# Second cross attention: one unit in 14 turned by TensorE instead of two, and one ScalarE copy of the queries instead of two

## The diff under test

Unit 4 of each pair is now turned by a DMA transpose, like its neighbours; only unit 11 stays with TensorE and VectorE. SyncE's program runs `transpose(i, s)` for every unit that is not in `TURNED`, so it now has 13 a pair. In slot 4 that transpose stands ahead of `load_P(i, 1)`; it waits for the unit's probabilities and, as for units 5 and 6, for the values of the previous pair's last group (`pv_ready`), whose buffer it takes. The waits for bank 7 that named unit 4 are replaced. ScalarE keeps a quarter of the queries of both batches with one instruction.

```diff
--- before.py
+++ after.py
@@ -1915,8 +1915,8 @@
     NG = len(GROUP_UNITS)
     VALUES = {s: (g, s - UPS - GROUP_UNITS[g][0]) for g in range(NG) for s in (u + UPS for u in GROUP_UNITS[g])}
     EVACUATE = {max(GROUP_UNITS[g]) + UPS: g for g in range(NG)}
-    TURNED = (GA, UPS + GA)
-    ROUNDS = {GA: (GA + 2, GA + 6, GA + 7), UPS + GA: (NU - 1, NU, NU + 1)}
+    TURNED = (UPS + GA,)
+    ROUNDS = {UPS + GA: (NU - 1, NU, NU + 1)}
     NR = 3
     TURN_AT = {slot: (u, r) for u in TURNED for r, slot in enumerate(ROUNDS[u])}
     H_SLOT = [0, 1, 2, 0, 3, 1, 2, 0, 1, 2, 0, 3, 1, 2]
@@ -2235,16 +2235,10 @@
                     pe.wait_ge(turn_kept[u], this(i, r, NR))
                 else:
                     pe.wait_ge(h2_ready, this(i, NL * (u + 1), NL * NU))
-                if u == TURNED[0] and r == 0:
-                    pe.wait_ge(turn_kept[TURNED[1]], last(i, NR, NR))
-                    if not end:
-                        pe.wait_ge(q_kept, q_count(i + 1, NB - 1))
-                if u == TURNED[0] and r == 1 and not first:
-                    pe.wait_ge(t.r_ready, this(i - 1))
-                if u == TURNED[1] and r == 0:
-                    pe.wait_ge(turn_kept[TURNED[0]], this(i, NR, NR))
-                    if not first:
-                        pe.wait_ge(t.logits_kept, this(i - 1))
+                if r == 0 and first:
+                    pe.wait_ge(q_kept, q_count(i + 1, NB - 1))
+                elif r == 0:
+                    pe.wait_ge(t.logits_kept, this(i - 1))
                 for j in range(KT // NR):
                     for x in range(2):
                         kt = r * (KT // NR) + j
@@ -2274,16 +2268,19 @@
                     c = PROJECT[s]
 
                     if not first:
-                        pe.wait_ge(turn_kept[TURNED[1]], last(i, NR, NR))
+                        pe.wait_ge(turn_kept[TURNED[0]], last(i, NR, NR))
                     pe.wait_ge(q_kept, q_count(i + 1, c - 1))
                     project(i + 1, c)
                 if s in OUTPUT and not first:
                     if s == min(OUTPUT):
-                        pe.wait_ge(turn_kept[TURNED[0]], this(i, 1, NR))
+                        if end:
+                            pe.wait_ge(turn_kept[TURNED[0]], last(i, NR, NR))
+                        else:
+                            pe.wait_ge(q_kept, q_count(i + 1, NB - 1))
                     outputs(i - 1, OUTPUT[s])
                 if s == STORE and not first:
 
-                    pe.wait_ge(turn_kept[TURNED[0]], this(i, NR, NR))
+                    pe.wait_ge(t.r_ready, this(i - 1))
                     t.tensor_transpose(pe, i - 1, 0, psum[:, 7, 128:256])
                 at = turn_at(i, s)
                 if at and (s >= UPS - 1 or not first):
@@ -2395,10 +2392,10 @@
             def epilogue():
                 i = PAIRS - 1
                 inverse(i, NU - 1)
-                keep_turned(i, TURNED[1], 0)
+                keep_turned(i, TURNED[0], 0)
                 low_part(i, NU - 1)
-                keep_turned(i, TURNED[1], 1)
-                keep_turned(i, TURNED[1], 2)
+                keep_turned(i, TURNED[0], 1)
+                keep_turned(i, TURNED[0], 2)
                 residual(i)
                 t.vector_normalise(dve, i, 0)
                 t.vector_logits(dve, i, 0, psum[:, 7, 0:E])
@@ -2432,11 +2429,9 @@
 
                     act.wait_ge(q_lo_ready, last(i, 2, 2))
                 act.wait_ge(q_ready, q_count(i, c))
-                for b in range(2):
-                    done = nc.scalar.activation(
-                        q_full[:, b, :, c * HB:(c + 1) * HB].rearrange("p s h -> p h s"),
-                        psum[:, bank, 0:HB * 2 * S].rearrange("p (h b s) -> p h b s", h=HB, b=2)[:, :, b, :],
-                        ACT.Copy, scale=1.0 / Q_UNIT)
+                done = nc.scalar.activation(
+                    q_full[:, :, :, c * HB:(c + 1) * HB].rearrange("p b s h -> p h b s"),
+                    psum[:, bank, 0:HB * 2 * S].rearrange("p (h b s) -> p h b s", h=HB, b=2), ACT.Copy, scale=1.0 / Q_UNIT)
                 done.then_inc(q_kept, 1)
 
             def exponentials(i, s):
```

## What the kernel has to compute

```python
q = (xn @ w_q).reshape(B, SQ, NUM_HEADS, DIM_HEAD)
kv = context @ w_kv
k, v = jnp.split(kv, 2, axis=-1)
...
scores = jnp.einsum('bqhd,bkhd->bhqk', q * SCALE, k)
attn = jax.nn.softmax(scores, axis=-1)
out = jnp.einsum('bhqk,bkhd->bqhd', attn, v).reshape(B, SQ, INNER)
out = out @ w_out + b_out
return out * jnp.tanh(gate[0])
```

## The kernel as it stood

| what | before |
|---|---|
| time, median of 3 | 1923.11 us (1921.07 to 1924.34) |
| the profiled execution | 1922.08 us, span 1920.4 us |
| busy, share of the span | PE 87%, DVE 82%, ACT 66%, POOL 48% |
| the phase of the change | 16 pairs, each 67.2 us between 900 and 1300 us |
| granted TensorE clock in the middle of the phase | 1.00 |
| DMA engines' busy share there | 0.87 to 0.90 |
| VectorE copy of a turned round (L2351) | 0.692 us each, six a pair |
| last matmul of the values in slot 6 (L2228), the same pair as in rows 2 below | starts at 1009.71 us |
| ScalarE copies of a quarter of the queries (L2436) | 0.560 us each, 0.92 us for two |
| load of `ctxP` (L2029), issue to landing | 4.3 us |

### One profiled run, no edit

How to read it: one execution, slowest core, us unless ns; L and a number is a source line. 1 busy time by engine, 2 the same in 40 slices (tenths; PEclk the granted TensorE clock), 3 DMA queues, 4 the chain that set the end, 5 groups by cost and what they waited for, 6 DMA issues and landing times. The chain is left out here.

```text
span 1920.4 us, 34799 instructions
## 1 busy us (share of the span) xinstructions
PE 1676.0 (87%) x10393; PEld 1019.1 (53%) x10393; DVE 1582.6 (82%) x2949; ACT 1266.6 (66%) x2096; POOL 923.8 (48%) x721
## 2 busy tenths in 40 slices
PE   4887996889957589999999999999999999994997
PEld 2554665777732245445544544554554455453886
DVE  4985785877757699999999999999999999985887
ACT  2441332877722688878887887888788788864553
POOL 4640111363322774656657565565656657421333
PEclk9987998799977699999999999999999999997998
DMA  5202884211100399888898988988898898983231
GB/s 194 85 0 83 327 332 179 86 39 48 39 33 0 85 194 197 182 179 195 180 192 183 191 185 176 200 180 188 182 192 187 173 205 175 180 153 118 46 77 31
DMA packets 632267, 281.86 MB, mean 147 GB/s; under 512 B 601852, under 2 KB 606236, under 8 KB 631452
## 3 DMA queue, kind: packets, MB, share of 16 engines
q1 hardware_dynamic: 632204, 281.10, 63.1%
HBM read 129.02 MB, written 1.05 MB: 68 GB/s over the span
## 5 line engine op out<-in xcount | busy, mean ns | idle before, releaser
L2345 DVE SCALAR_TENSOR_TENSOR xa_h<-xa_psum,xa_rinv,xa_h 128x500 f16<-128x500 f32 x672 | 452.7, 729 | 0.9 <-ACT xa_h L2464 0.7
L2464 ACT ACTIVATE xa_h<-xa_psum,xa_rinv 128x1000 f16<-128x1000 f32 x448 | 370.6, 880 | 51.4 <-DVE xa_rinv L2336 51.1
L2448 ACT ACTIVATE xa_psum<-xa_psum,xa_bias,unscale_s 128x1500 f32<-128x1500 f32 x224 | 352.4, 1573 | 7.5
L2201 PE MATMUL xa_psum<-xa_c_hi,xa_q_hi 128*128 128x500 f16 x672 | 258.0, 384 | 56.5 <-DVE xa_h L2345 54.0
L2325 DVE TENSOR_REDUCE xa_psum<-xa_psum 128x1 f32<-128x1000 f32 x224 | 269.3, 1202 | 11.6 <-PE xa_psum L2203 11.5
L2226 PE MATMUL xa_psum<-xa_prT,xa_n_hi 128*128 128x512 f16 (+1 forms) x768 | 271.0, 353 | 3.4 <-issue 1.6
L2227 PE MATMUL xa_psum<-xa_prT,xa_n_hi 128*128 128x512 f16 (+1 forms) x768 | 270.9, 353 | 0.0
L2228 PE MATMUL xa_psum<-xa_prT,xa_n_lo 128*128 128x512 f16 (+1 forms) x768 | 270.8, 353 | 0.0
L2202 PE MATMUL xa_psum<-xa_c_lo,xa_q_hi 128*128 128x500 f16 x672 | 253.3, 377 | 0.0
L2203 PE MATMUL xa_psum<-xa_c_hi,xa_q_lo 128*128 128x500 f16 x672 | 253.1, 377 | 0.0
L2108 POOL TENSOR_SCALAR xa_ctxT<-xa_ctxT,scales 128x1500 f32<-128x1500 f32 x31 | 128.0, 4128 | 174.4 <-DMA xa_ctxT<-in_ctxT 174.0
(11 more groups left out here) (327 smaller groups left out, 3669.6 us busy)
## 6 DMA issues: line engine op xcount, KB each, us to landing
ctxN<-in_ctxP SPq DMA_DIRECT2D x16, 1536.0 KB, 9.4
xa_ctxP<-in_ctxP SPq DMA_DIRECT2D x32, 768.0 KB, 4.3
ctxT<-in_ctxT SPq DMA_DIRECT2D x16, 1500.0 KB, 6.3
xa_ctxT<-in_ctxT SPq DMA_DIRECT2D x32, 750.0 KB, 4.8
moe_spread<-weight_rows SPq DMA_DIRECT2D x16, 1024.0 KB, 8.4
xa_prT<-xa_h SPq DMA_TRANSPOSE x192, 5.5
up<-in_F_up SPq DMA_DIRECT2D x1, 2048.0 KB, 7.9
down<-in_F_down SPq DMA_DIRECT2D x1, 2048.0 KB, 12.0
```

Of the source, the lines that this page charges most:

```text
L2201: nc.tensor.matmul(out, qh, c_hi[:, b, a:z], start=True, stop=False)
L2345: nc.vector.scalar_tensor_tensor(low, psum[:, bank + a:bank + z, 0:W], rinv[:, s % 2, :], high, ALU.mult, ALU.subtract).then_inc(h2_ready, 1)
L2448: nc.scalar.activation(psum[:, bank:bank + 3, 0:W], psum[:, bank:bank + 3, 0:W], ACT.Exp, bias=bias[:, s % 2, :], scale=k.unscale_s[:, :], ...
L2464: nc.scalar.activation(h[:, H_SLOT[s], 0, a * W:z * W].rearrange("p (a c) -> p a c", c=W), psum[:, bank + a:bank + z, 0:W], ACT.Identity, ...
```

## Timing with the edit

Change in run time: +0.64%.

The changed kernel takes 1935.2 us (median of 5, 1932.05 to 1937.49), the kernel before 1923.11 us (1918.41 to 1924.41); the ratio is 1.0064, interval 1.0052 to 1.0076. The profiled execution has a span of 1931.6 us (1920.4 before).

What follows compares the result with a forecast made beforehand. VectorE, end to end with ScalarE's exponential, was taken to bound the changed phase. Some 21 us gain against 22 to 36 us stall made it 1 to 15 us slower: likeliest 1929 us, range 1912 to 1942.

Steps and rivals of the forecast that it cites:

- The stall: VectorE's residual waits for the late gated row: 1.5 to 2.4 us idle per pair from the second, 22 to 36 us.
- The gain: Copies of turned rounds removed from VectorE and the joined ScalarE copy: 1.3 us per pair, some 21 us in 16 pairs.
- Steps 11 and 12: VectorE's removed copies of turned rounds in these steps should return about 0.6 us each.
- The joined ScalarE copy: ScalarE's copy of queries, joined into one instruction, may give about 0.1 us per pair.
- Step 7 gives nothing: VectorE's copy removed there returns nothing: TensorE runs without a gap through the output matmuls and the maximum already waits.
- The strongest way to the other side: Stall stays under 1 us and the kernel takes about 1911 us; chance of faster 0.26.
- the two ways named to it: Either the load of ctxP lands early enough, or step 7 gives its 0.6 us back; stall then under 1 us.
- Transposes and buffers: The delayed transpose of unit 5, whose buffer unit 8 takes over three steps later, should just be in time.
- The DMA engines: Little effect expected from them, at a share below nine tenths busy.

## Review

### Why the prediction was right, and where its terms were off

**The main cause.** The kernel became 0.64% slower because the new DMA transpose of unit 4 stands ahead of a context load in SyncE's queue. It waits some 2 us for the values whose buffer it takes and then holds the queue for 3.60 us, GpSimd gets the load late and so makes the small row `xg` late, and VectorE, which works on the path, idles 1.92 us for that row in step 10 of a pair. With the load alone issued ahead of the transpose the kernel took 1900.75 us, 0.9882 of before, with as many transposes: the placement costs 34 us, the change without it gains 21 us, and 34 less 21 is the 12 to 13 us measured.

**The stall: right in mechanism, and within the range in size.** It was forecast that the transpose would wait for the values of slot 6, the load go out about 6.2 us later than before, GpSimd start about 3.1 us later and VectorE idle 1.5 to 2.4 us. The forecast's own rows give 1.6 us of that (the row `xg` ready at 1028.3, wanted at 1026.72); no row stands behind the 2.4. Setting the two traces together at the bias of step 6 (1009.72 before, 1007.93 after), the load went out 6.06 us later, GpSimd started 3.38 us later, and the idle time was 1.92 us. The 0.3 us over the rows' 1.6 lie between the load and GpSimd: 5.04 us from the load's issue to the start of the scaling, where 4.6 us were reckoned. Over the 15 pairs with a residual the idle time was 1.78 to 2.27 us, 30.2 us together. SyncE's wait for the values is in the list of waits (640 to 1740 us):

```profile
SPq L2043 <- PE xa_psum L2228: 33.2, 14, 2.7
```

The page of the Trainium skill "DMA: Bandwidth & Descriptors", section "Anatomy of one DMA — SWDGE (gpsimd) path", has it that DMA engines do not wait on semaphores and that a wait is held by the issuing sequencer before dispatch. The trace agrees: the load, whose own condition (the split of the half before it) had been met at 989.89, went out only at 1012.33, behind SyncE's wait for the transpose and the transpose itself.

**The lateness came to VectorE by one row.** That it was this chain and no other was forecast from row starts alone, and two runs bear it out. With the row made ahead of the splitting, and the load still late by 3.27 us, the kernel took 1902.55 us, 0.9900 of before. With the load made still later in the kernel before, which has one transpose less, step 10 grew by 3.66 us and the time to 1984.62 us. The order explains it with and without the added transpose.

**The gain: right in sum, not in its parts.** Forecast was 1.3 us a pair; with the stall taken away a pair was 1.31 us shorter (66.15 against 67.46 us). Steps 11 and 12 gave 0.60 us each, as forecast from one pair of rows. Step 10 gave 0.11 us, not forecast. The joined ScalarE copy was put at 0.1 us and gave nothing: alone it took 1.0009 of before (0.9997 to 1.0020). Its rows in the traces of the changed kernel (one copy of 448 elements) and of the kernel before (two of 224) say why:

```profile
991.93 0.91 ACT L2432 ACTIVATE xa_q_full<-xa_psum 128x448 f32<-128x448 f32 x1
```

```profile
1002.85 0.92 ACT L2436 ACTIVATE xa_q_full<-xa_psum 128x224 f32<-128x224 f32 x2
```

**Step 7 gives nothing: right, with the right reason, but it shows in step 8.** It was forecast that the copy removed from step 7 would return nothing, because TensorE works without a gap through the output matmuls and VectorE waits for it. VectorE's removed copy in step 7 shortened that step from 5.00 to 4.40 us, and step 8 grew from 4.63 to 5.24 us. In the changed kernel VectorE's maximum of step 8 waits for the scores, which TensorE starts only behind the output matmuls:

```profile
1012.71 1.50 PE L2255 MATMUL xa_psum<-value_out,xa_on 128*128 128x128 f32 x12
...
1015.51 1.21 DVE L2322 TENSOR_REDUCE xa_psum<-xa_psum 128x1 f32<-128x1000 f32 x1 [0.78 <-PE xa_psum L2203]
```

The same wait was 0.17 us before:

```profile
1017.30 1.21 DVE L2325 TENSOR_REDUCE xa_psum<-xa_psum 128x1 f32<-128x1000 f32 x1 [0.17 <-PE xa_psum L2203]
```

With half of the output matmuls left out on both sides step 8 took 4.57 us (with the load ahead of the transpose), and a pair was 1.7 us shorter than before, not 1.3. The 0.17 us that step 8 was then still over a free step are TensorE's too: the maximum starts 0.05 us behind the end of the scores that it reads.

**The time.** Forecast was 1929 us and a loss of 1 to 15 us; it was 1935.2 us and a loss of 12.1 us. The loss adds up to about 12 us: 30.2 us of stall, less 21 us of gain, and 3 us more because in three pairs, the last among them, TensorE's clock fell after the stall and added about 1 us to step 11. The middle of the forecast's own terms, 29 less 21 us, is 8 us and 1931 us; 1929 us lies 2 us under that. The clock was no term of the forecast. The load took 4.7 us to land (median of the phase), where the 4.3 us of before were carried over; the reason was not tried. The strongest way to the other side, a stall under 1 us, did not come about, as the smallest was 1.78 us. One of the two ways named to it could not have led there: the late row hangs on the values of slot 6, so a gain in step 7 would bring VectorE to its residual sooner and make the stall longer by as much (worked out from the chain, not tried).

**Transposes and buffers: nearly right.** It was forecast that the delayed transpose of unit 5 would just be in time for its buffer. ScalarE now waited for a transpose 13 times in the phase, 10.5 us in all; the kernel before has no such wait, and with the load ahead of the transpose there was one, of 1.0 us. In the first and the last pair the wait, 1.90 and 1.81 us, lengthened step 9 (5.47 and 5.37 us, against 4.27 and 4.95 before). In the pairs between it hid behind other waits, as in this row of step 8, where the transpose of unit 5 is named; the instruction starts 0.09 us behind the end of the reciprocal (1019.82, 0.17 us long), which is the distance in step 7 too:

```profile
1020.08 1.66 ACT L2459 ACTIVATE xa_h<-xa_psum,xa_rinv 128x1000 f16<-128x1000 f32 x2 [0.48 <-DMA xa_prT<-xa_h]
```

The DMA engines, of which little was expected at a share below nine tenths, had 0.93 in the changed kernel from 900 to 1300 us and 0.98 with the load ahead, which was the fastest of the full kernels: their share was not the limit. Whether a fourteenth transpose would still fit was not tried.

### What to carry to other kernels

When a transfer is added to an in-order queue, look at what is issued behind it, and follow the first delayed item through the next engine's program order to the first thing that the bounding engine reads; here that was a row of 0.46 us of work. A removed piece of work is worth its time only in steps where no other engine is within that time of being the limit: of three equal copies, two paid. And since the fault was in an order and not in an amount, moving one line on either side of it (the load in SyncE's order, or the row in GpSimd's) turned a loss of 0.6% into a gain of 1.0 to 1.2%.

### What the runs showed of the hardware that was not expected

**A short stall can cost TensorE's clock.** In three of the pairs of the changed kernel TensorE stood idle for 2.50, 2.72 and 2.89 us during the residual's stall, and the granted clock behind it was 0.50 for some 3 us, the lower level of 1.2 GHz, and matmuls of 500 columns took 0.62 us instead of 0.38. The length of the idle time alone does not tell the pairs apart: in others TensorE idled 2.51 to 2.91 us there, and the clock stayed at 1.00. Two stretches of the windows of the changed kernel (us; PE, PEld, DVE, ACT, POOL busy; granted clock, share of the DMA engines, GB/s), and a matmul row of the second stretch:

```profile
1164.00:1166.50 2.50, 0.04 (x1) 0.00 (x0) 2.37 (x4) 0.59 (x2) 0.72 (x2) 0.96 1.15 216
1166.50:1169.50 3.00, 2.96 (x8) 1.10 (x9) 1.83 (x5) 3.00 (x5) 0.00 (x0) 0.50 0.94 233
```

```profile
1166.54 0.60 PE L2201 MATMUL xa_psum<-xa_c_hi,xa_q_hi 128*128 128x500 f16 x1 [2.50 <-DVE xa_h L2342]
```

Step 11 of that pair took 5.45 us, not 4.40. With the later load in the kernel before, where the stall is twice as long, the clock went down in 14 of 15 pairs, though TensorE's idle time ahead of the scores, where the trace names it, was 2.44 to 2.92 us and so hardly longer; in some pairs another of 0.9 to 1.7 us stands ahead of it. What decides was not tried. The clock was 0.97 in the mean from 700 to 1700 us, against 1.00 before. A stall's price is then more than its length: 62.7 us were measured there, where 15 stalls of 3.66 us make 55 us.

**One ScalarE copy took 1.56 ns for each further element.** The joined copy of 448 elements takes 0.91 us and a copy of 224 elements 0.56 us, that is 1.56 ns for each further element. ScalarE's evacuations into `on`, which write runs of neighbouring elements, take 0.57 us for 384 and 0.68 us for 512 elements, 0.84 ns for each further one. The page of the Trainium skill "ScalarE: Activation LUTs", section "What ACT_TABLE_LOAD costs", gives 186 ns and 0.833 ns an element for an ACTIVATE with immediate scale and bias. An estimate by it would be 0.56 us for 448 elements; 0.91 us were measured, and here the measurement decides. The copy writes `q_full` 64 bytes apart; that this distance is the reason was not tried.
